# Distance attention written out without a loop, with stacks for three groups of heads and another wait on GpSimd

### What does this kernel compute?

```python
scores = einsum('bhid,bhjd->bhij', qh, kh) / sqrt(DH)
p = softmax(where(maskb, scores, -1e32)) * maskb
cum, tot = cumsum(p, -1), sum(p, -1, keepdims=True)
dist_scores = sqrt(clip((tot - cum) * abs(j - i), 0, None))
total_effect = clip(exp(dist_scores * gamma * diff), 1e-5, 1e5)
scores = softmax(where(maskb, scores * total_effect, -1e32))
scores = scores.at[:, :, 0, :].set(0.0)
out = einsum('bhij,bhjd->bhid', scores, vh)
```

### What does the change do?

The loop of the distance attention is written out. Its stacks hold three groups of four heads in place of two, and a load waits for the group three back in place of two back. On GpSimd the wait for VectorE's faded product (`sf_done`) is moved from before the distance product to after it, and the second product of a unit waits for VectorE's clip of the unit before. To make room, two tiles (`oT`, `amr`) now lie in a part of `ctxT`.

```diff
 class Stacks:
-    def __init__(self, c, ctx, tag, qs, ks):
+    def __init__(self, c, ctx, tag, qs, ks, groups=2):
-        self.q = c.sb(ctx, tag + "q_stack", [P, 8, S], BF16)
-        self.k = c.sb(ctx, tag + "k_stack", [P, 8, S], BF16)
-        self.loaded = [c.sem(f"{tag}group_loaded{i}") for i in range(2)]
-    def load(self, sp, b, hg, rows=range(6)):
-        dk, half = 16, hg % 2
+        self.q = c.sb(ctx, tag + "q_stack", [P, 4 * groups, S], BF16)
+        self.k = c.sb(ctx, tag + "k_stack", [P, 4 * groups, S], BF16)
+        self.loaded = [c.sem(f"{tag}group_loaded{i}") for i in range(groups)]
+    def load(self, sp, b, hg, rows=range(6), part=None):
+        dk = 16
+        half = hg % 2 if part is None else part
...
-        oT = c.sb(ctx, tag + "o_turned", [P, S], F32)
-        amr = c.sb(ctx, tag + "all_masked_row", [P, TB, P], F32)
+        oT = c.ctxT[:, 1, 0:S]
+        amr = c.ctxT[:, 1, S:2 * S].rearrange("p (t q) -> p t q", t=TB)
...
-            for k in range(-2, 8):
-                body(k, k % 8, k // 2)
-            with eng.Fori(1, 7) as r:
-                for i in range(8):
-                    body(r * 8 + i, i, r * 4 + i // 2)
-            for k in range(56, U + 6):
+            for k in range(-2, U + 6):
                 body(k, k % 8, k // 2)
...
-                    sp.wait_ge(b_done, 16 * (g - 1))
-                    stacks.load(sp, g // 4, g % 4)
+                    wait_pos(sp, b_done, 16 * (g - 2))
+                    stacks.load(sp, g // 4, g % 4, part=g % 3)
...
-                def scores(to, u, i, t):
+                def scores(to, u, t):
+                    i = u % 12
...
-                        pe.wait_ge(group_loaded[i // 4], (u // 8) * LOADS + LOADS)
+                        pe.wait_ge(group_loaded[u // 4 % 3], (u // 12) * LOADS + LOADS)
...
                     for half in range(2):
-                        if there(k + (-2)):
-                            pool.wait_ge(sf_done, k * TB + (2 * half + 2 - 2 * TB))
+                        if half and there(k + (-1)):
+                            pool.wait_ge(clip_done, k)
                         if there(k + 1):
                             distance(k + 1, (i + 1) % 8, half)
                         if there(k + (-2)):
+                            pool.wait_ge(sf_done, k * TB + (2 * half + 2 - 2 * TB))
                             max_parts(k + (-2), (i - 2) % 8, half)
...
-        stacks = Stacks(c, ctx, tag, qs, ks)
+        stacks = Stacks(c, ctx, tag, qs, ks, 3)
```

More of the change, by code:

```diff
@@ L2778, in first_scores @@
                     if t == 0 and i % 4 == 0:
-                        pe.wait_ge(group_loaded[i // 4], (u // 8) * LOADS + LOADS)
+                        pe.wait_ge(group_loaded[u // 4 % 3], (u // 12) * LOADS + LOADS)
                     wait_pos(pe, e_done, u * TB + (t - 1))
-                    scores(sA[:, t % 2, :], u, i, t).then_inc(a_done, 1)
+                    scores(sA[:, t % 2, :], u, t).then_inc(a_done, 1)
                 def second_scores(u, i, t):
                     wait_pos(pe, sf_done, u * TB + (t - 1))
-                    scores(sB[:, t % 2, :], u, i, t).then_inc(b_done, 1)
+                    scores(sB[:, t % 2, :], u, t).then_inc(b_done, 1)
                 def turn_faded(u, i, t):
@@ L2940, in turned_copy @@
                     wait_pos(act, o_done, g)
-                    nc.scalar.copy(oT[:], op[:]).then_inc(oT_copied, 1)
+                    nc.scalar.copy(oT, op[:]).then_inc(oT_copied, 1)
                 def body(k, i, g):
@@ L2966, in _ @@
             def _(dve):
-                nc.vector.memset(amr[:], 0.0)
+                nc.vector.memset(amr, 0.0)
                 nc.vector.memset(beside[:], 0.0)
```

### What did one profiled run look like?

One profiled execution on the slowest core, in us unless ns is written; L12 is line 12 of the kernel. 1 busy time (PEld: TensorE's weight loads), 2 busy tenths in 40 slices (PEclk: granted clock), 3 DMA queues, 4 the chain that ended last, 5 costly groups with the idle time before them and its releaser, 6 DMA issues. The chain is left out here.

```text
span 3301.4 us, 47876 instructions
## 1 busy us (share of the span) xinstructions
PE 2793.6 (85%) x14900; PEld 1573.7 (48%) x14900; DVE 1921.3 (58%) x4757; ACT 1731.5 (52%) x2884; POOL 849.6 (26%) x957
## 2 busy tenths in 40 slices
PE   7899879779999996657799789999668888888877
PEld 3233349734545453324222359997324444444453
DVE  6777641265565655006788511114589898999963
ACT  3566421156555653002577423332479898898853
POOL 4100020110000000003200030003467777777740
PEclk8899989989999999788899899999879898999998
DMA  5111156410000001891222339994410000100101
GB/s 168 46 54 48 58 192 227 165 37 0 1 1 1 1 1 79 357 395 62 82 59 59 114 133 351 343 346 163 149 34 20 20 25 10 26 19 10 26 29 47
DMA packets 161775, 326.54 MB, mean 99 GB/s; under 512 B 29408, under 2 KB 128480, under 8 KB 138208
## 3 DMA queue, kind: packets, MB, share of 16 engines
q1 hardware_dynamic: 152128, 304.78, 26.6%
q0 software_dynamic: 4608, 12.59, 1.2%
q10 hardware_dynamic: 4896, 7.35, 0.7%
HBM read 275.22 MB, written 49.28 MB: 98 GB/s over the span
## 5 line engine op out<-in xcount | busy, mean ns | idle before, releaser
L2870 POOL TENSOR_TENSOR L3x_fade<-L3x_behind,L3x_apart 128x1024 f32<-128x1024 f32 x128 | 280.0, 2187 | 155.9 <-DVE L3x_mx L3007 94.0
L2989 DVE TENSOR_TENSOR_SCAN L3x_behind<-L3x_first_exp,L3x_beside_scan 128x513 f32<-128x513 f32 x256 | 309.7, 1210 | 0.0
L1319 ACT ACTIVATE L1x_probs<-L1x_scores,L1x_neg_max 128x512 f32<-128x512 f32 x256 | 173.7, 684 | 218.5 <-DVE L1x_neg_max L1371 218.5
L1371 DVE TENSOR_REDUCE L1x_neg_max<-L1x_scores 128x2 f32<-128x1024 f32 x128 | 156.6, 1224 | 143.9 <-PE L1x_scores L1219 143.9
L2795 PE MATMUL L3x_probs_tp<-identity,L3x_fade 128*128 128x128 f32 x1024 | 169.3, 291 | 64.5 <-POOL L3x_neg_max_parts L2879 64.4
L1652 ACT ACTIVATE L2f_hiddenT<-L2f_hidden_ps,L2f_b1s 128x128 f32<-128x128 f32 x320 | 100.2, 364 | 208.3 <-PE L2f_hidden_ps L1587 208.3
L795 DVE CUSTOM_DVE_ANT_0 L0x_masked_scores<-L0x_s,L0x_mask_q 128x512 f32<-128x512 f32 x256 | 167.1, 685 | 61.3 <-issue 55.2
L2795 PEld LDWEIGHTS L3x_probs_tp<-identity,L3x_fade 128*128 128x128 f32 x1024 | 132.5, 150 | 141.2 <-POOL L3x_neg_max_parts L2879 80.8
L2907 ACT ACTIVATE L3x_first_exp<-L3x_scores,L3x_nm 128x512 f32<-128x512 f32 x256 | 181.7, 710 | 30.2 <-DVE L3x_nm L2981 27.7
L2981 DVE TENSOR_REDUCE L3x_nm<-L3x_scores 128x1 f32<-128x512 f32 x256 | 173.5, 678 | 34.0 <-PE L3x_scores L2775 33.9
L2935 ACT ACTIVATE L3x_probs_T<-L3x_probs_tp 128x512 f32<-128x512 f32 x256 | 159.2, 622 | 63.9 <-PE L3x_probs_tp L2798 63.9
(11 more groups left out here) (537 smaller groups left out, 6323.3 us busy)
## 6 DMA issues: line engine op xcount, KB each, us to landing
L2f_w1s<-in_L_w SPq DMA_DIRECT2D x40, 1024.0 KB, 7.5
L2f_w2s<-in_L_w SPq DMA_DIRECT2D x40, 1024.0 KB, 6.3
L1f_w1s<-in_L_w SPq DMA_DIRECT2D x32, 1024.0 KB, 16.0
L1f_w2s<-in_L_w SPq DMA_DIRECT2D x32, 1024.0 KB, 10.6
L0f_w1s<-in_L_w SPq DMA_DIRECT2D x16, 1024.0 KB, 6.0
L0f_w2s<-in_L_w SPq DMA_DIRECT2D x16, 1024.0 KB, 5.2
L0x_q_stack<-L0x_q_parts SPq DMA_DIRECT2D x96, 64.0 KB, 2.6
L0x_k_stack<-L0x_k_parts SPq DMA_DIRECT2D x96, 64.0 KB, 2.7
```

What stands on the lines that cost most here:

```text
L1319: nc.scalar.activation(p[:, n % 3, h, :], s[:, n % 2, h, :], ACT.Exp, bias=nmax[:, n % 4, h:h + 1], accum_out=den[:, n % 4, h:h + 1]).then ...
L2870: nc.gpsimd.tensor_tensor(fz[:, f:f + 2, :], bs[:, fb:fb + 2, 0:S], w, ALU.mult).then_inc(y_done, 1)
L2989: nc.vector.tensor_tensor_scan(bs[:, f, :], ex[:, t, :], beside[:, 0:1].to_broadcast([P, S + 1]), 0.0, ALU.add, ALU.bypass).then_inc(f_don ...
```

### How fast was the old version?

| | before |
|---|---|
| median of 3 runs | 3304.3 us (3299.71 to 3312.23) |
| profiled execution, its own time | 3303.58 us |
| span of the profile | 3301.4 us |
| TensorE busy | 2793.6 us (85%) |
| VectorE busy | 1921.3 us (58%) |
| ScalarE busy | 1731.5 us (52%) |
| GpSimd busy | 849.6 us (26%) |

### What was expected?

With VectorE relieved, ScalarE's 10.7 us a unit was taken as the bound; with some 4% idle, about 11.2 us, 0.8 less than 12.0, saving about 51 us over 64 units: 3253 us, range 3228 to 3284.

### What happened to the run time?

The kernel now needs 2.5% less time.

The changed kernel takes 3220.7 us (median of 4 runs, 3218.86 to 3224.5), against 3303.72 us before in the same comparison (4 runs): ratio 0.975, 95% interval 0.9733 to 0.9767.

What follows compares the result with a forecast made beforehand.

Steps and rivals of the forecast that it cites:

- the stack wait: Distance attention, group starts: TensorE's wait for the freshly loaded stack, 34.7 us in 12 times, should go with three stack groups.
- VectorE's 47 us of idle time in 600 us: Distance attention, steady part: VectorE's waits of 27.8 + 11.8 + 7.6 us, most of which should go with the stack wait.
- The clip: VectorE's clip stands behind GpSimd's product: 1.48 us on average, 0.6 to 0.7 undisturbed, freeing about 0.8 us a unit.
- with some 4% of idle left, a unit takes about 11.2 us: Distance attention: new unit length after both repairs, 0.8 us less than before, about 51 us over 64 units.
- ScalarE's work, 10.7 us a unit: Distance attention: ScalarE as the next limit once VectorE is relieved, 537.11 us busy over 50 units.
- 12.0 us for the unit before: Distance attention before the change: unit length from 50 counted clips in 600 us of the steady part.
- The remark on the loop: Distance attention's loop: loop ends and register arithmetic cost little that could be seen in the profile rows; no figure given.
- fetching the written-out programs would stall the engines: Written-out distance attention: fetch stalls of VectorE or ScalarE over 1.6 us a unit lose the gain, ending near 3330 us.

### Why was the prediction too small?

In what follows a unit is the work of one head of one batch (64 in all), a stack holds queries and keys for a group of four heads, and the clip is VectorE's half of the clip at 1e-5 (one a unit). Unit lengths are those between the starts of the clips, over the 53 units from the fifth on.

**The main cause of the gain is the stack wait.** With room for two stacks, TensorE's first scores of each of 14 groups waited for transfers from DRAM (40.5 us in all in the kernel before). With the loop written out, adding the third stack alone took the time from 3288.3 to 3234.2 us: 54 of the 83 us. Added last, on top of the new order on GpSimd, it was worth 3294.4 - 3220.7 = 74 us. The unit at a group start fell from 15.4 to 10.6 us. The forecast had this mechanism right, and that most of VectorE's 47 us of idle time in 600 us would go. One group start cost more than its wait of about 2.9 us on TensorE: a unit there was some 4 us longer than the mean of the others. After the wait TensorE's matmuls also ran slower. In the kernel before, the same matmul takes 0.39 us at the end of a wait and 0.63 us a little later (start, duration in us, engine, line, operation, wait in brackets):

```profile
2676.10 0.39 PE L2774 MATMUL L3x_scores<-L3x_k_stack,L3x_q_stack 96*128 96x512 bf16 x1 [2.48 <-DMA L3x_k_stack<-L3x_k_parts]
...
2680.42 0.63 PE L2774 MATMUL L3x_scores<-L3x_k_stack,L3x_q_stack 96*128 96x512 bf16 x1
```

The granted clock from 2680 to 2682 us is 0.50, the lower of the two levels, 1.2 GHz and not 2.4. From 2500 to 3100 us 39 of the score matmuls that read the stacks took over 0.55 us in the kernel before, and none with the loop written out and three stacks, where the granted clock is 1.00. How much of the 54 us is the clock and how much the wait itself, no run separates.

**The clip: right in mechanism, worth little by itself.** The forecast said that VectorE's clip stands behind GpSimd's product, would take 0.6 to 0.7 us undisturbed, and would give back 0.8 us a unit. On average it fell from 1.45 to 0.73 us, with a shortest of 0.67. The Trainium skill, "SBUF — State Buffer", section "SBUF: two separate sides", says that certain VectorE operations and GpSimd's share a port pair that one holds for its whole instruction while the other blocks. The trace agrees: in the 53 units compared of the kernel before, every clip longer than 0.7 us ended 0.54 to 0.57 us after a product that it had overlapped. But on top of the third stack the new order on GpSimd was worth only 3234.2 - 3220.7 = 13.5 us, and with two stacks nothing: 3294.4 us with it and 3288.3 without, since each group start then waited longer (54.0 us for the stacks in place of 41.0). GpSimd's added wait for the clip does nothing visible. Without it the kernel took 3224.3 us with a clip of 0.72 us, and its interval overlaps that of the change. Moving GpSimd's wait for VectorE's faded product behind its own product is what shortened the clip.

**The step that failed is "with some 4% of idle left, a unit takes about 11.2 us".** The forecast rightly took ScalarE's work, 10.7 us a unit, as the next limit, and then added idle time that had no row of its own. It did not stay: ScalarE is busy 498.4 of 500 us after the change, its operations repeat every 10.57 us in 46 of the 53 units compared, and with the seven longer ones a unit takes 10.67 us, against 12.14 before. That is 1.47 us less, not 0.8, and over the 53 units 78 us. Of the 0.67 us that the forecast lacked, 0.53 are the idle time; the rest comes from its 12.0 us for the unit before, counted as 50 clips in 600 us, where the starts of the clips give 12.14. That ScalarE sets the pace was shown by halving one of its exponentials: the kernel fell by another 17 us to 3203.8 us, and a unit to 10.30 us, with VectorE busy all the time.

**The remark on the loop was wrong as well.** The forecast said that loop ends and register arithmetic cost little that could be seen. Writing out all loops alone brought 16 us (3288.3 us), and writing out GpSimd's alone brought as much (3285.9 us beside 3306.6). The cost was no idle time of VectorE. GpSimd's product began 0.34 us after its release in the loop and 0.07 to 0.09 us after it written out, and the stretch from there to GpSimd's own clip, with two copies in it, was 0.14 us shorter written out; GpSimd's next product, behind which the clip stands, came earlier by that, and the clip fell from 1.45 to 1.09 us on average. The traces before showed the lost time as a busy VectorE. In the forecast's sum this is no term of its own, since the sum starts from ScalarE's work; the lost time lay in the unit before.

The forecast feared that fetching the written-out programs would stall the engines, losing the gain at over 1.6 us a unit and ending near 3330 us. By its own unit of 11.2 us, 0.8 us would already have lost the gain, and no row gave either figure. Such a stall did not show: VectorE had no idle time at all with the loop written out and three stacks.

The shares, 16 + 54 + 13.5 us, hold for adding the parts in this order: loop, third stack, GpSimd's order. Whether the loop would still cost 16 us beside three stacks and the new order was not tried.

### What carries over to other kernels?

If one engine would be next to limit and nothing shows what should keep it idle, take its own work per unit as the new length, and let the range, not the likeliest time, hold the idle time that may be left. An operation whose duration varies from 0.68 to 2.5 us with the same shape, as the clip's did here, can hold a wait inside its busy time; follow what the other engine does at its end, and the ring back to it, before calling loop arithmetic free. When two repairs act on the same pipeline, ask which one gives back the other's gain: a faster unit only makes a transfer asked for a fixed number of units ahead come later.

### What was not expected of the hardware?

The changed kernel still has seven single units of 11.7 to 12.4 us among units of 10.1 to 10.8 (by VectorE's clip). At one of them TensorE first waits for ScalarE, and its matmuls are then slower (timeline of the changed kernel):

```profile
2503.65 0.39 PE L2771 MATMUL L3x_scores<-L3x_k_stack,L3x_q_stack 96*128 96x512 bf16 x1 [1.24 <-ACT L3x_first_exp L2905]
...
2507.91 0.63 PE L2771 MATMUL L3x_scores<-L3x_k_stack,L3x_q_stack 96*128 96x512 bf16 x1
...
2509.01 0.69 DVE L2979 TENSOR_REDUCE L3x_nm<-L3x_scores 128x1 f32<-128x512 f32 x1 [1.39 <-PE L3x_scores L2772]
```

The same matmul takes 0.39 and then 0.63 us, and VectorE waits 1.39 us for it; the granted clock from 2500 to 2520 us is 0.91. From 2470 to 3080 us such matmuls of over 0.55 us stand only at the seven long units. With half of one of ScalarE's exponentials left out no such unit is left, and the clock is 1.00. By the starts of ScalarE's operations the 53 units compared got 19.7 us shorter with that: 5.9 us are the seven long units, the other 13.8 us the shorter step of the ordinary units. What starts a long unit is not shown.

The wake-up of GpSimd was the other surprise: for the same wait 0.34 or 0.35 us inside the loop and 0.07 to 0.09 us outside it, in one and the same kernel (the one before).
